# A scratch clear between the embedding gathers, and single-pair transposes in the last quarter

## The edit

A clear between gathers, other constants of the order, other batches.

From the gather of index 24 on (the 25th), GpSimd clears a scratch tile of 128 columns and waits for that clear before it issues the gather. The model of the order takes 1.45 us for such a gather in place of 1.25. The last quarter's transposes go in 13 batches (three of two field pairs, ten of one) in place of eight of two. Three constants of the model move: `X_WAIT` (pieces of work between transposes that don't follow a sum) from 10 to 8, `MARGIN` (added to the begin of a transpose when candidates are compared) from 1.0 to 0.3, and `NEAR` (how soon the products of a group of sums must be ready, among others) from 0.3 to 0.5.

```diff
 BATCHES = [2, 2, 2, 1, 1, 1, 1, 2, 2, 2]
+LAST_BATCHES = [2, 2, 2] + 10 * [1]
...
-X_WAIT, MLP_WAIT = 10, 16
+X_WAIT, MLP_WAIT = 8, 16
...
-ACT_SLACK, DVE_SLACK, MARGIN, NEAR, LAST_LEAD, POOL_AFTER = 0.5, 0.6, 1.0, 0.3, 0.1, 4.0
+ACT_SLACK, DVE_SLACK, MARGIN, NEAR, LAST_LEAD, POOL_AFTER = 0.5, 0.6, 0.3, 0.5, 0.1, 4.0
...
+PAUSED, PAUSE, PITCH = 24, 128, 1.45
...
-        for n in BATCHES if q == 0 else [2] * (FP // 2):
+        for n in BATCHES if q == 0 else LAST_BATCHES if q == QUARTERS - 1 else [2] * (FP // 2):
...
-            self.gathered.append(begin + GATHER)
+            self.gathered.append(begin + (GATHER if g < PAUSED else PITCH))
...
+        pause = sb("pause", [P, PAUSE])
...
+        paused = sem("paused")
...
                         if before:
 
                             pool.wait_ge(multiplied, before)
+                        if first_gather(q, m) + n >= PAUSED:
+                            nc.gpsimd.memset(pause[:, :], 0.0).then_inc(paused, 1)
+                            pool.wait_ge(paused, first_gather(q, m) + n - PAUSED + 1)
                         pool.indirect_dma_start(
```

## The program it belongs to

```python
e = jnp.stack([tbl_0[ids[:, 0]], ..., tbl_31[ids[:, 31]]], axis=1)   # (1024, 32, 64)
idx_i, idx_j = np.triu_indices(32, k=1)                               # 496 pairs
left = jnp.einsum('bpd,pde->bpe', e[:, idx_i, :], L0_rec_W)           # W: (496, 64, 64)
z = jnp.sum(left * e[:, idx_j, :], axis=-1)                           # (1024, 496)
h = jnp.concatenate([z, dense_ctx], axis=1)                           # (1024, 512)
h = jnp.maximum(h @ W_top1 + b_top1, 0.0)                             # 512 -> 512
h = jnp.maximum(h @ W_top2 + b_top2, 0.0)                             # 512 -> 256
y = h @ W_top3                                                        # 256 -> 1
```

## Baseline

| what | value |
|---|---|
| median time | 424.79 us (424.55 to 425.72) |
| the profiled execution's own time | 425.92 us |
| its span in the profile | 423.8 us |
| TensorE busy | 379.3 us (90%) |
| VectorE busy | 334.6 us (79%) |
| ScalarE busy | 325.5 us (77%) |
| GpSimd busy | 278.3 us (66%) |
| mean granted TensorE clock | 0.992 |

### Its profile

One profiled execution on the slowest core, in us unless ns is written; L12 is line 12 of the kernel. 1 busy time (PEld: TensorE's weight loads), 2 busy tenths in 40 slices (PEclk: granted clock), 3 DMA queues, 4 the chain that ended last, 5 costly groups with the idle time before them and its releaser, 6 DMA issues.

```text
span 423.8 us, 8845 instructions
## 1 busy us (share of the span) xinstructions
PE 379.3 (90%) x2440; PEld 206.9 (49%) x2440; DVE 334.6 (79%) x293; ACT 325.5 (77%) x2511; POOL 278.3 (66%) x326
## 2 busy tenths in 40 slices
PE   0125899999798998999999999999999999999997
PEld 0013345545354454656554556565555455556455
DVE  0003799989799986998999999899998998979840
ACT  1000789999998979968989895886979995994842
POOL 6777677777777775666677577645767668867300
PEclk9997999999999999999999999999999999999999
DMA  6999991131111110011111011101111110000000
GB/s 126 178 165 173 174 159 27 29 113 30 26 29 26 29 26 24 19 27 23 22 30 27 24 26 28 26 16 23 26 25 27 26 24 19 2 1 2 0 2 1
DMA packets 44680, 18.87 MB, mean 45 GB/s; under 512 B 39764, under 2 KB 40280, under 8 KB 44632
## 3 DMA queue, kind: packets, MB, share of 16 engines
q1 hardware_dynamic: 36120, 8.86, 15.7%
q0 software_dynamic: 8512, 9.45, 10.1%
HBM read 18.29 MB, written 0.00 MB: 43 GB/s over the span
## 4 chain that ended last, share of the span: by engine, by line
PE 67%; ACT 20%; issue 4%; POOL 3%; DVE 3%; DMA 2%; DVEq 0%; ACTq 0%
PE left L845 20%; PE left L840 18%; ACT row_products L737 18%; PE z_sum L866 11%; PE turned L884 5%; POOL rows L625 3%; PE turned L805 3%; PE turned L906 3%; PE left L853 3%; DVE column_products L672 2%; PE left L884 2%; DMA rows<-in_tbl_dram,ids_sb 1%; ACT X L720 1%; PE turned L915 1%; PE left L906 1%
## 5 line engine op out<-in xcount | busy, mean ns | idle before, releaser
L625 POOL DMA_INDIRECT rows<-in_tbl_dram,ids_sb x256 | 241.6, 944 | 107.2 <-issue 61.3
L737 ACT ACTIVATE row_products<-row_products 128x64 f32<-128x64 f32 x1216 | 290.6, 246 | 9.8 <-DVE row_products L692 9.8
L737 ACT ACTIVATION_READ_ACCUMULATOR row_products<-row_products 128x1 f32 x1216 | 234.2, 193 | 0.0
L692 DVE TENSOR_TENSOR row_products<-left,rows 128x1024 f32<-128x1024 f32 x120 | 142.9, 1216 | 31.1 <-PE left L845 30.6
L684 DVE TENSOR_TENSOR column_products<-left,X 128x1024 f32<-128x1024 f32 x104 | 124.2, 1214 | 37.9 <-PE left L840 37.9
L845 PE MATMUL left<-w_sb,X 64*128 64x512 f32 x480 | 126.0, 623 | 5.5 <-DVE column_products L684 1.9
L840 PE MATMUL left<-X,w_sb 64*128 64x256 f32 x960 | 125.0, 391 | 3.1 <-ACT X L720 1.8
L840 PEld LDWEIGHTS left<-X,w_sb 64*128 64x128 f32 x960 | 90.5, 189 | 51.9 <-issue 19.7
L845 PEld LDWEIGHTS left<-w_sb,X 64*128 64x128 f32 x480 | 42.0, 188 | 46.1 <-issue 22.4
L866 PE MATMUL z_sum<-column_products,ones_window 128*32 128x512 f32 x512 | 61.9, 598 | 0.0
L720 ACT ACTIVATE X<-turned 128x512 f32<-128x512 f32 (+1 forms) x34 | 19.0, 559 | 43.7 <-PE turned L805 43.7
(11 more groups left out here) (30 smaller groups left out, 77.9 us busy)
## 6 DMA issues: line engine op xcount, KB each, us to landing
rows<-in_tbl_dram,ids_sb POOLq DMA_INDIRECT x256, 2.4
w_sb<-in_W_top_dram SPq DMA_DIRECT2D x1, 512.0 KB
w_sb<-in_L_rec_W_dram SPq DMA_DIRECT2D x1, 496.0 KB
w_sb<-in_L_rec_W_dram SPq DMA_DIRECT2D x1, 480.0 KB
w_sb<-in_L_rec_W_dram SPq DMA_DIRECT2D x1, 464.0 KB
w_sb<-in_L_rec_W_dram SPq DMA_DIRECT2D x1, 448.0 KB
w_sb<-in_L_rec_W_dram SPq DMA_DIRECT2D x1, 432.0 KB
w_sb<-in_L_rec_W_dram SPq DMA_DIRECT2D x1, 416.0 KB
```

What stands on the lines that cost most here:

```text
L625: pool.indirect_dma_start(out=rows[:, q % 2 * QT + t, f * D:(f + 1) * D], out_offset=None, in_=tables[f], in_offset=bass.IndirectOffsetOnA ...
L692: nc.vector.tensor_tensor(row_products[:, n % ROW_PRODS, :, :], left[:, s, :, :], rows[:, t:t + 1, 2 * D * c:2 * D * (c + 4)].to_broadcast ...
L737: ins = nc.scalar.activation(product, product, ACT.Copy, accum_out=z_nat[:, tile, column:column + 1])
```

## Measured

New time over old: 1.0509, so slower.

The changed kernel takes 446.93 us (median of 8 runs), the kernel before 425.62 us (8 runs): ratio 1.0509, interval 1.0488 to 1.0529, or 21.3 us more. The profiled execution took 446.99 us, its span is 444.8 us. It lies far outside the range of the prediction.

The account below looks back on a forecast made before the run. TensorE was taken to bound the kernel from about 60 us on. The sum was 424.8 + 1 (first quarter) + 1.75 (batches) - 2 (order), about 425.5 us, with 420.5 to 429.5 us as the range.

Parts of the forecast that it names:

- That TensorE bounds the kernel from 60 us on: Whole kernel: TensorE busy for all of 60 to 90 us and 89.94 of 90 us from 180 on; only the start leaves room.
- That the clears add about what the gathers had waited, so that they count for 0 after the first quarter: Gathers, 90 to 380 us: 192 clears of about 0.2 us make 38 us, about what waits of over 30 us held; 0.
- its only one: New order closes more bubbles in the first 180 us, saves 20 changes of kind: 421.5 us; faster by over 0.3%: 0.35.
- That TensorE shows no wait for rows, so later rows cost nothing: Gathers, 90 to 380 us: they run closer to their users, but TensorE shows no wait for rows there; counted as 0.
- That the granted clock stays: Whole kernel: not stated in the prediction, whose sum has no term for a change of clock.
- That five more batches cost 1.5 to 2 us: Last quarter's transposes: each of five more batches costs 0.2 us to return to work plus 0.1 to 0.2 us to begin.
- That the new order gives back 2 us: Sums, transposes, projections: wider NEAR and smaller MARGIN put work of one kind side by side or close idle gaps; 2 us off.
- The first quarter, where 1 us had been put down: First quarter: 40 gathers slowed; transposes wait 0.8 us longer per batch of four gathers until work piles up; about +1 us.

## Afterwards

### Why the prediction was wrong

The kernel took 446.93 us where 425.5 us and at most 429.5 us had been forecast. The main cause of the 21.3 us is that the clear and its wait make the stream of gathers slower than the work that consumes it, so that GpSimd sets the pace for most of the run. That is shown three ways. With the clear alone added to the old order the kernel took 455.43 us against 426.74, 28.7 us more, and its last gather started 28.8 us later. With the new order and no clear it took 435.21 us: about 13 of the 21.3 us go with the clear, and 8.5 us stay, which are the new order's. And with the new order and the clear ahead of every second gather only it took 433.63 us: half of the clears were free. The two costs don't add up, 28.7 and 8.5 us alone and 21.3 us together.

A rival would be that the clears slow down the other engines' own instructions. The profiles speak against it: VectorE's multiply takes 1,217 ns with the clears and 1,216 without, a gather 950 and 944 ns, and its data land after 2.4 us in both.

- **That TensorE bounds the kernel from 60 us on.** Right for the kernel before in most stretches, but not in all: in 90 to 180 us TensorE was busy for 84.7 of 90 us, and of the chain of work that ended last 57% of that stretch are ScalarE's row sums. For the changed kernel it was taken as given, which was the mistake. The kernel before runs in balance: its gathers are held back until pieces are multiplied, and from the 25th to the last, 34.0 to 354.4 us, they come every 1.39 us (320.4 us over 231 steps, the four gathers of weight rows among them). At their own pace, 1.25 us, 231 steps and those four take 294 us. The room is the difference, 27 us, and their waiting for VectorE, 43.9 us in 56 times less 0.30 us that each gap has anyway, comes to the same 27 us. Nearly all of the room comes after 159 us: from 61 to 159 us the gathers run back to back, and by 151 us the changed kernel's are 15.9 us late.
- **That the clears add about what the gathers had waited, so that they count for 0 after the first quarter.** This is the step that failed. The forecast took 0.2 us for a clear from a constant of the model. The clear itself takes 0.218 us, and the wait for it takes 73.5 us in 232 times, 0.317 us each, where the gap without a clear is 0.30. So a clear adds 0.235 us, 54.5 us in all, and each gather behind it takes 950 ns in place of 944, 1.4 us more. The room was 27 us, and 54.5 + 1.4 - 27 = 28.9 us is what the last gather should come later; 28.8 us was measured with the old order, 29.1 us in the changed kernel. The new order's gathers wait for pieces for 35.5 us when there is no clear, so there the clear should cost 54.5 + 1.4 - 35.5 = 20.4 us; the last gather moved from 363.0 to 383.5 us. From about 160 us on a gather comes every 1.51 us, 97 us for the 64 of a quarter, where the kernel before, at one every 1.39 us, took 89. The forecast's own 0.2 us would also have given 46 us over 231 steps, and 46 - 27 = 19 us of delay; it set 38 us against "over 30", which held the 0.30 us of each gap, and called the two about equal. It had no rival in which the gathers become the slowest stage; its only one went to the faster side.
- **That TensorE shows no wait for rows, so later rows cost nothing.** The absence of waits says that rows come in time at that pace, and nothing of how much slower they may come. In the changed kernel TensorE had 122 matmul records in 130 to 160 us where it had 178 (126 with the clear alone, 163 with the new order alone), and the profile has six waits of the transposes that the gathers ended, 34.4 us in all, where it had two with 27.5 us, and four more, 7.5 us, for which it shows no cause, where it had one of 3.8 us.
- **That the granted clock stays.** The sum had no term for it. In 130 to 160 us the mean granted clock is 0.83 against 1.00 before, after TensorE had stood idle. Right behind such a gap, in the changed kernel's timeline, twelve records of one kind take 5.49 us, where twelve of that kind at a granted clock of 1.00 take 2.85 us (the chain of the changed kernel, from 75.99 us):

```profile
144.84 0.63 PE L815 MATMUL turned<-ident,rows 128*128 128x128 f32 x4 [2.07 <-DMA rows<-in_tbl_dram,ids_sb]
...
146.25 5.49 PE L855 MATMUL left<-w_sb,X 64*128 64x512 f32 x12 [0.78 <-ACT X L730]
```

  That is the lower of its two levels, 1.2 GHz in place of 2.4. TensorE's busy time is 389.0 us, and 383.2 us in the same order without the clear, 5.8 us less. The Trainium skill, "TensorE: Matmul & The Clock Gate", Part 1, says that the lower level is the default and that activity lifts it; the trace agrees, with 0.83 in the stretch that holds the waits and 1.00 in the stretches where TensorE is all but always busy, and the second batch of transposes, after 9.5 us of idle time, takes 1.09 us where a later one takes 0.63.
- **That five more batches cost 1.5 to 2 us.** The sign was right and the size too small: with these batches alone the kernel took 4.5 us more. In the profile, whose execution was the fastest of its six and 3.8 us longer in span, TensorE's busy time grew by 2.0 us, which is the size of the term, though 0.1 to 0.2 us of each batch had been a guess that no row shows. The other 1.8 us are idle time, for which the term had nothing: a row sum that VectorE finishes late holds up the last transpose of pair sums for 3.0 us, and two waits of 1.1 us in the kernel before are gone.
- **That the new order gives back 2 us.** It had little to rest on, as it said itself, and it doesn't hold for the gathers as they were: with the three constants and the batches, made for gathers of 1.25 us, the kernel took 433.41 us against 426.56, 1.7% more. Of that the batches alone have 1.3%; what is left for the constants isn't clear of the intervals (1.0139 to 1.0204 against 1.0106 to 1.0161). With slow gathers the same order does pay: it took 446.93 us where the old order with the clear took 455.43. From the start of the last gather to the end it needs 61 us (444.8 - 383.5) against 69 us (451.8 - 383.2). In the kernel before that stretch is 69 us too (423.8 - 354.4), and 70 us in the new order without the clear (432.7 - 363.0), so the new order shortens it only where the gathers come late. That the single-pair batches are what shortens it, by letting work begin as soon as one pair has landed, is argued and wasn't tried alone.

The first quarter, where 1 us had been put down, wasn't taken apart. From 60 to 90 us TensorE was busy for 27.96 us in place of 30.00, but the new order without the clear had only 26.85 there, and the old order with the clear 29.12, so the larger part of that loss is the new order's.

The Trainium skill, "DMA: Bandwidth & Descriptors", section "SWDGE vs HWDGE vs iDMA", says that a DMA issued from GpSimd has its descriptors computed by software there. The trace agrees: each gather keeps GpSimd for 0.95 us, and the clear begins only after it. So a clear and a gather add up, although the DMA engines have room: their busy share in the changed kernel is 0.24 over 60 to 90 us and 0.11 over 130 to 160 us.

### What to carry to other kernels

Where a stage is held back by a wait, divide the stretch by the count of its instructions to get the pace that the consumer sets, and hold the stage's own pace beside it; the difference is all that may be added, and what goes past it makes the stage's last instruction later by as much (28.9 us worked out, 28.8 measured). What the kernel pays of that depends on the order of the rest: 28.7 us of 28.8 with the old order, about 13 of 20.5 with the new one. Do it stretch by stretch, since room that comes late doesn't help a stretch ahead of it: TensorE lost most in 130 to 160 us here, where the gathers had had no room at all. An engine that shows many small waits has less room than their sum, as each holds a fixed piece (0.30 us here) that is there without any wait as well. For a pause on an engine take the step from start to start, not the instruction's length and not a constant in the code: here it grew from 1.25 to 1.44 and then 1.51 us.

### What the runs showed of the hardware that had not been expected

A gather behind a clear that it waits for starts 0.27 us after the clear's end, and 0.56 us after it every fourth time from about 160 us on. In all three runs with a clear ahead of every gather that begins at the same gather, the 110th; with a clear ahead of every second gather it doesn't occur at all, and the steps are 1.26 and 1.44 us in turn. What the fourth does wasn't tried. Without a clear the gap between gathers is 0.30 us, also where a wait was already met. And the clear begins right at the end of the gather before it, where a gather would take 0.30 us to begin, so that the two gaps don't add up: the step grows from 1.25 to 1.44 us, less than the 0.49 us of clear and wait.
